# Second attention of a two-layer transformer block: routing in single parts, joins behind the state, and an earlier last root

**Trace summary.** How to read it: one execution, slowest core, us unless ns; L and a number is a source line. 1 busy time by engine, 2 the same in 40 slices (tenths; PEclk the granted TensorE clock), 3 DMA queues, 4 the chain that set the end, 5 groups by cost and what they waited for, 6 DMA issues and landing times.

```text
span 1013.8 us, 22330 instructions
## 1 busy us (share of the span) xinstructions
PE 866.2 (85%) x7923; PEld 768.6 (76%) x7923; DVE 693.8 (68%) x1800; ACT 568.5 (56%) x1184; POOL 619.8 (61%) x607
## 2 busy tenths in 40 slices
PE   4799899899798897976887979977689999998982
PEld 4688788798788887864665656655489999997982
DVE  6878877855566886592788797787455656666764
ACT  4755654343555547455866666654256666655550
POOL 2256767666016665474776767884777777565554
PEclk9999999999799999897998998997889999999997
DMA  9699961131678887561111111112737777798985
GB/s 269 216 407 395 394 255 48 45 87 51 214 239 270 274 266 217 176 216 58 36 36 28 35 33 37 41 45 69 276 115 257 259 266 264 242 312 317 305 300 153
DMA packets 130510, 190.67 MB, mean 188 GB/s; under 512 B 15872, under 2 KB 85504, under 8 KB 130272
## 3 DMA queue, kind: packets, MB, share of 16 engines
q1 hardware_dynamic: 95520, 139.90, 40.7%
q0 software_dynamic: 16832, 34.77, 10.7%
q10 hardware_dynamic: 18048, 14.58, 4.8%
HBM read 110.47 MB, written 80.84 MB: 189 GB/s over the span
## 4 chain that ended last, share of the span: by engine, by line
PE 51%; DVE 15%; ACT 8%; DMA 8%; SPq 7%; issue 7%; POOL 4%; ACTq 0%; DVEq 0%; POOLq 0%
PE pair L824 9%; DMA ex_stage<-in_experts 6%; PE pair L691 3%; PE pair L771 3%; PE pair L770 3%; PE pair L772 3%; PE pair L918 3%; ACT a_rows L1535 3%; PE pair L941 2%; POOL sent L1837 2%; PE pair L801 2%; PE pair L611 2%; PE pair L869 2%; SPq L490 2%; PE pair L949 2%
## 5 line engine op out<-in xcount | busy, mean ns | idle before, releaser
L1837 POOL DMA_INDIRECT sent<-a_rows,slot x224 | 221.2, 988 | 100.1 <-issue 53.6
L1848 POOL DMA_INDIRECT ex_joined<-outs,slot x128 | 130.5, 1019 | 128.3 <-PE pair L763 81.0
L1934 POOL DMA_INDIRECT back<-ex_tile_out,address x142 | 152.6, 1074 | 77.9 <-DVE ex_tile_out L1367 40.1
L1653 ACT ACTIVATE ex_w_hi<-ex_stage 128x768 fp32r<-128x768 f32 (+1 forms) x72 | 67.8, 942 | 153.8 <-DMA ex_stage<-in_experts 144.1
L770 PE MATMUL pair<-ex_x_hi,ex_w_hi 128*128 128x256 f32 x497 | 148.8, 299 | 0.2
L1319 DVE TENSOR_TENSOR ex_w_lo<-ex_stage,ex_w_hi 128x768 fp32r<-128x768 f32 (+1 forms) x72 | 77.6, 1078 | 102.8 <-ACT ex_w_hi L1653 102.7
L771 PE MATMUL pair<-ex_x_lo,ex_w_hi 128*128 128x256 f32 x497 | 142.4, 286 | 0.0
L772 PE MATMUL pair<-ex_x_hi,ex_w_lo 128*128 128x256 f32 x497 | 142.2, 286 | 0.0
L824 PE MATMUL pair<-ex_stage,ex_hid 128*128 128x128 f32 x1136 | 132.5, 275 | 0.0
L824 PEld LDWEIGHTS pair<-ex_stage,ex_hid 128*128 128x128 f32 x1136 | 129.9, 192 | 0.0
L1678 ACT ACTIVATE ex_hid<-pair,ex_stage 128x256 f32<-128x256 f32 x284 | 107.4, 496 | 0.5 <-PE pair L772 0.4
(11 more groups left out here) (239 smaller groups left out, 2086.4 us busy)
## 6 DMA issues: line engine op xcount, KB each, us to landing
ex_stage<-in_experts SPq DMA_DIRECT2D x72, 578.0 KB
outs<-v_heads SPq DMA_DIRECT2D x8, 4352.0 KB, 33.7
ex_stage<-in_experts SPq DMA_DIRECT2D x72, 320.0 KB
ex_tile_in<-sent SPq DMA_DIRECT2D x72, 128.0 KB
outs<-ex_tile_out SPq DMA_DIRECT2D x71, 128.0 KB, 2.4
ex_joined<-back ACTq DMA_DIRECT2D x16, 512.0 KB, 6.5
ex_tile_in<-sent SPq DMA_DIRECT2D x54, 132.0 KB
X<-in_x SPq DMA_DIRECT2D x16, 256.0 KB, 5.4
```

The costliest lines, as they stand in the source:

```text
L1837: pool.indirect_dma_start(out=sent[layer], out_offset=bass.IndirectOffsetOnAxis(ap=slot_i[layer][k][:, s, j:j + 1], axis=0), in_=rows[laye ...
L1848: pool.indirect_dma_start(out=joined[g % NJOIN][:, j, k, :], out_offset=None, in_=outs, in_offset=bass.IndirectOffsetOnAxis(ap=slot_i[0][k ...
L1934: pool.indirect_dma_start(out=back, out_offset=bass.IndirectOffsetOnAxis(ap=address[i % NSIDE][:, s // HALF, s % HALF:s % HALF + 1], axis= ...
```

**Old kernel.**

| what | value |
|---|---|
| time, median of 3 runs | 1013.43 us |
| profiled execution, its own time | 1015.37 us |
| its span, first to last instruction | 1013.8 us |
| mean granted TensorE clock | 0.949 |
| busy share of the span: PE, VectorE, ScalarE, GpSimd | 85%, 68%, 56%, 61% |
| first query operation of the second attention on VectorE | 465.60 us |
| second expert stage | from about 738 us to the end |

**Reference program.**

```python
xn = _layernorm(x)                      # layer 0: linear attention, SiLU experts, one shared expert
x = x + attention0(xn) + experts0(xn)
xn = _layernorm(x)                      # layer 1
# attention1, 8 heads of 16:
q, k = elu(xn @ Wq.T + bq), elu(xn @ Wk.T + bk); u, v = silu(...), silu(...)
energy = (q @ k.T) * tril(ones)         # in each sequence and head
out = u * rms_norm(energy @ v, scale) @ Wo.T + bo
# experts1: softmax of xn @ w_router.T, top two, weights made to sum to one
experts = gelu(xn @ w1[e] + b1[e]) @ w2[e] + b2[e]
x = x + out + sum_of_two(weight * experts)
```

**Modification.** The parts of the routing of layer 1 are spread over other steps and slots, and the order of tiles is cut into three parts. Groups 8, 9 and 10 are joined one step sooner; a join stands behind the state product instead of ahead of it. The last root stands ahead of GpSimd's transfers of its step. The first expert tile's split stands inside the last attention step but one. SyncE writes the padding of layer 1 behind the loads of the first four expert tiles. In the second expert stage the final additions come ahead of the next split, and one wait comes behind the bias addition.

```diff
 STATS = ({...},
-         {n - 5: (n,) for n in range(8, 16)})
+         {2: (8,), 3: (9,), 4: (10,), **{n - 5: (n,) for n in range(11, 16)}})
-RANKS = ({...}, {1: 0, 6: 1, 10: 2, 14: 3})
-TABLE = (14, 16)
+RANKS = ({...}, {1: 0, 6: 1, 12: 2, 14: 3})
+TABLE = (14, 17)
 ROUTE = (
...
-    {5: (1, ("", "a", "b", "c")), 6: (1, ("d", "e", "f", "")), 7: (1, ("", "g", "h", "")),
-     9: (2, ("", "a", "b", "c")), 10: (2, ("d", "e", "f", "")), 11: (2, ("", "g", "h", "")),
-     13: (3, ("", "a", "b", "c")), 14: (3, ("d", "e", "f", "")), 15: (3, ("", "g", "h", "i")), 16: (3, ("j", "", "", ""))},
+    {5: ((1, 1, "a"), (2, 1, "b"), (3, 1, "c")), 6: ((0, 1, "d"),), 7: ((2, 1, "e"),), 8: ((2, 1, "f"),), 9: ((2, 1, "g"),), 10: ((3, 1, "h"),),
+     11: ((1, 2, "a"), (2, 2, "b"), (3, 2, "c")), 12: ((0, 2, "d"), (1, 2, "e"), (2, 2, "f")),
+     13: ((0, 2, "g"), (1, 2, "h"), (2, 3, "ab"), (3, 3, "c")), 14: ((0, 3, "d"), (1, 3, "e"), (2, 3, "f")),
+     15: ((2, 3, "i"), (3, 3, "k")), 16: ((0, 3, "g"), (2, 3, "h"), (3, 3, "l")), 17: ((0, 3, "j"),)},
 )
@@ SyncE @@
...
+                if layer == 0:
+                    fill_tails(layer)
...
                 for n in range(NTILES):
                     i = layer * NTILES + n
+                    if layer == 1 and n == NIN:
+                        fill_tails(layer)
@@ VectorE: order_of_tiles ("i") becomes tiles_begun ("i", to the maximum with full_f),
@@ order_of_tiles ("k", to the mask of each tile's place), rows_of_tiles ("l", the rest)
...
@@ VectorE, weigh1 @@
-                dve.wait_ge(down_done, i + 1)
                 own(dve.tensor_tensor(b2o[:], b2, bo1[:].unsqueeze(1).to_broadcast([P, 2, C]), ALU.add))
                 k = halves(n)
+                dve.wait_ge(down_done, i + 1)
@@ VectorE, a step of the second attention @@
                 if new:
                     units1(g)
                 route(1, step, 1)
+                if new:
+                    state1(g)
                 for n in STATS[1].get(step, ()):
                     collect0(n, 0)
                     collect0(n, 1)
-                if new:
-                    state1(g)
-                for n in STATS[1].get(step, ()):
                     statistics(1, n)
                 route(1, step, 2)
+                if step == NG + LEAD + 1:
+                    split_weights(1, 0)
+                    split_rows(1, 0, 4)
                 if last:
                     inverse_rms(y)
...
@@ VectorE, second expert stage @@
-            split_weights(1, 0)
-            split_rows(1, 0, 4)
             for n in range(NTILES + 1):
                 if n >= 2:
                     weigh1(n - 2)
+                if n in LAST_ADD:
+                    collect1(LAST_ADD[n])
...
-                if n in LAST_ADD:
-                    collect1(LAST_ADD[n])
@@ GpSimd, a step of the second attention @@
+                if last and not old:
+                    roots(y)
                 transfer(0)
                 transfer(1)
...
-                if last:
+                if last and old:
                     roots(y)
                 transfer(4)
```

More of the change, by code:

```diff
@@ L82 @@
           {1: (0, 1, 2, 3), 3: (4, 5), 4: (6, 7), **{n - 3: (n,) for n in range(8, 16)}})
-RANKS = ({3 * i + 3: i for i in range(4)}, {1: 0, 6: 1, 10: 2, 14: 3})
-TABLE = (14, 16)
+RANKS = ({3 * i + 3: i for i in range(4)}, {1: 0, 6: 1, 12: 2, 14: 3})
+TABLE = (14, 17)
 ROUTE = (
-    {**{3 * i + 2: (i, ("a", "b", "", "c")) for i in range(4)}, **{3 * i + 3: (i, ("d", "e", "f", "")) for i in range(4)},
-     **{3 * i + 4: (i, ("g", "h", "", "")) for i in range(3)}, 13: (3, ("g", "h", "", "i")), 14: (3, ("", "j", "", ""))},
[3 rows of a table removed]
+    {**{3 * i + 2: ((0, i, "a"), (1, i, "b"), (3, i, "c")) for i in range(4)},
+     **{3 * i + 3: ((0, i, "d"), (1, i, "e"), (2, i, "f")) for i in range(4)},
+     **{3 * i + 4: ((0, i, "g"), (1, i, "h")) for i in range(3)},
[5 rows of a table added]
 )
-NO_ROUTE = (0, ("", "", "", ""))
 SENDS = ({4: ((0, 0, 9),), 5: ((0, 9, 18),), 6: ((0, 18, 27),), 7: ((0, 27, 32), (1, 0, 4)), 8: ((1, 4, 13),), 9: ((1, 13, 22),),
@@ L504, in sync_program, with fill_tails @@
                 sp.dma_start(empty[:, n:n + 17, :], flat(flat_heads(v_heads[1])[:, 0:GT, :]).unsqueeze(1).to_broadcast([P, 17, 4 * C])).then_inc(empty_dma, 16)
+            def fill_tails(layer):
+                sp.wait_ge(padding_dma, 16)
+                for e in range(E):
+                    r = sp.value_load(starts_i[layer][0:1, e:e + 1], min_val=0, max_val=DUMMY - SLOTS)
+                    sp.dma_start(sent[layer][bass.ds(r, SLOTS), :].rearrange("(p s) c -> p s c", p=P),
+                                 padding[e * SLOTS:(e + 1) * SLOTS, 0:(C, ROW)[layer]].rearrange("(p s) c -> p s c", p=P)).then_inc(tails_dma, 16)
             places = []
@@ L1133, in row_gates, with tiles_begun @@
                     dve.tensor_tensor(rows[layer][s][:, :, GATE + 1], p2[:], sl2[:], ALU.mult).then_inc(placed, 1)
-            def order_of_tiles(layer, s):
+            def tiles_begun(layer, s):
                 regions = const("regions").unsqueeze(1)
-                number = const("number")
-                begin, mine, end, part = (c[:] for c in cells)
                 begun = tiles_f[:, 1:, :]
@@ L1153, in order_of_tiles @@
                     own(dve.tensor_tensor(begun, begun, full_f[:].unsqueeze(1).to_broadcast([P, NG + 1, E]), ALU.max))
+            def order_of_tiles(layer, s):
+                regions = const("regions").unsqueeze(1)
+                begin, mine, end = (c[:] for c in cells[0:3])
+                begun = tiles_f[:, 1:, :]
                 dve.tensor_reduce(tiles_sum[:], tiles_f[:, 0:NG + 1, :], AX, ALU.add)
@@ L1161, in order_of_tiles, with rows_of_tiles @@
                 dve.scalar_tensor_tensor(begin, begin, float(SLOTS), regions.to_broadcast([P, NG + 1, E]), ALU.mult, ALU.add)
-                own(dve.tensor_scalar(past[:, 1:], flat(end), number, None, ALU.is_le))
+                own(dve.tensor_scalar(past[:, 1:], flat(end), const("number"), None, ALU.is_le))
                 own(dve.tensor_tensor(flat(mine), past[:, 0:(NG + 1) * E], past[:, 1:], ALU.subtract))
+            def rows_of_tiles(layer, s):
+                number = const("number")
+                begin, mine, end, part = (c[:] for c in cells)
                 own(dve.tensor_tensor(part, mine, begin, ALU.mult))
@@ L1185, in vector_program @@
             routing = {"a": first_choice, "b": without_first, "c": second_choice, "d": read_ranks, "e": scan_ranks,
-                       "f": slots, "g": probabilities, "h": row_gates, "i": order_of_tiles, "j": tile_table}
+                       "f": slots, "g": probabilities, "h": row_gates, "i": tiles_begun, "k": order_of_tiles, "l": rows_of_tiles, "j": tile_table}
             def route(layer, step, slot):
-                s, names = ROUTE[layer].get(step, NO_ROUTE)
-                for name in names[slot]:
-                    routing[name](layer, s)
+                for where, s, names in ROUTE[layer].get(step, ()):
+                    for name in names if where == slot else "":
+                        routing[name](layer, s)
             dve.memset(ones_bf[:], 1.0)
@@ L1640, in scalar_program @@
                     columns(0, groups[1], 0)
-                s, names = ROUTE[0].get(step, NO_ROUTE)
-                if any("b" in n for n in names):
-                    exponentials(0, s)
+                for _, s, names in ROUTE[0].get(step, ()):
+                    if "b" in names:
+                        exponentials(0, s)
             def split_weights(layer, n):
@@ L1791, in scalar_program @@
                     columns(1, n, 1 - k)
-                s, names = ROUTE[1].get(step, NO_ROUTE)
-                if any("b" in n for n in names):
-                    exponentials(1, s)
+                for _, s, names in ROUTE[1].get(step, ()):
+                    if "b" in names:
+                        exponentials(1, s)
             def store(g):
```

**Estimate beforehand.** The prediction took each second-attention step to wait for VectorE in the middle, with PE nine tenths busy in the experts behind; 20 us from the steps plus some 6 us at the end made 26 us, giving 988 us, range 979 to 1000.

**Outcome.** Change in run time: -2.8%.

The changed kernel takes 986.51 us (median of four runs, 985.36 to 987.39), beside 1012.62 us for the kernel before in the same comparison (1011.47 to 1016.01): a ratio of 0.9724 with a 95% interval of 0.9696 to 0.9752, or 26 us less. Its profiled execution spans 984.7 us.

A forecast was written before the change was run, and what follows sets the result against it.

The forecast's parts named there:

- 20 us in the steps of the second attention: Second attention: summed saving of its steps, 4.5 + 14 - 2 + 5 - 1.5 = 20 us.
- 6 us behind them: Behind the attention steps: four transfers follow GpSimd's last root, first expert remainders no longer follow the last addition; some 6 us.
- step 15: Second attention: about 4.7 us of the order of tiles stay exposed, 2.3 us go into a PE wait; 5 us saved.
- Step 5: Second attention: keeps its routing parts and loses the join, from 18.0 to about 13.5 us.
- Steps 6, 7, 9 and 10: Second attention: each keeps a join and one routing part, say 14.7 us; from 73.1 us together to 59.
- step 16: Second attention: takes 2.6 us of the order of tiles; 1.5 us given back.
- step 14: Second attention: read as a step with little beside the round, 12.8 us.
- the join ahead of the state product: Crowded second-attention step: the state product waits behind the join, which is 2.44 us long.
- steps 8, 11 and 13: Second attention: these take parts on, costing 2 us in all.
- the gain behind the steps: End of the attention: earlier last root and first expert remainders freed from the last addition, some 6 us.
- what the attention saves should reach the end: Expert stage behind the attention: PE is kept nine tenths busy, so the attention's saving should shorten the whole time.
- strongest way to slower: Last stage of 275 us: PE with fewer gaps gets a tenth less clock, costing 27 us, time 1015 us; slower 0.03.

**Why the prediction came close, and where it missed.**

The prediction was 988 us, from 20 us in the steps of the second attention and 6 us behind them; 986.5 us was measured.

**The main cause is that VectorE's side work was spread over the steps.** A step here is one round of the second attention over a group of 512 tokens. VectorE's side work in it is the join (the first layer's expert results added to X), parts of the routing, and at the end the order of tiles. In the kernel before, a join and routing parts fell together in steps 5, 6, 7, 9 and 10, and two routing parts and the order of tiles in step 15. VectorE was busy 13.3 to 15.8 us of each of the five and 18.5 us of step 15, and PE waited 13.8 us in the five for the state product's result, which VectorE reached late; in the changed kernel it waits 0.7 us there. Steps 5 to 16 went from 194.8 to 177.7 us, 17.1 of a span that shrank by 29.1. With the old routing alone put back the kernel takes 993.6 us beside 986.5; with the old routing and the old place of the join, 997.1 us (0.9833 of the kernel before, 0.9802 to 0.9865, beside 0.9724, 0.9696 to 0.9752), with steps 5 to 16 at 188.15 us. Of the 17.1 us of step time, 10.5 thus belong to the routing and the join's place together. The other 6.65 us are argued and not shown: the three joins that come one step sooner are what is left of the change in these steps, and step 5, which has no join any more, is 3.7 us shorter in every kernel that has them early, but no kernel puts them back.

**Right: the size of the crowded steps.** Step 5 was to fall from 18.0 to 13.5 us and fell to 14.3. Steps 6, 7, 9 and 10 were to take 59 us together, by the likeness to step 8, and took 58.8 instead of 73.2 (13.4 to 15.8 us each, so single steps missed both ways). In step 15, 5 us were to be saved and 6.6 were: of the order of tiles 3.0 us were left in the exposed place behind the wait for PE, not 4.7, and 1.65 us of the difference are three additions that GpSimd held up before (last section). In step 16, 1.5 us were to be given back and none were: it takes 14.55 us instead of 14.65, for VectorE was busy 4.3 us more with the parts that came in, but PE, at a granted clock of 1.00 instead of 0.81, was busy 2.1 us less.

One reading behind these sums is off. The prediction took step 14 for one with little beside the round, at 12.8 us; it holds three routing parts. So parts without a join cost little in the kernel before (12.8 to 13.8 us in steps 11, 13 and 14, 12.8 in step 12 with none), a join alone made 14.1 us, and only both together made 17 to 19 us.

**Half right: why they fell.** The prediction named the join ahead of the state product as what holds the step, beside the crowding, and gave no part to the clock. The wait is as it said, but the join's place matters only while the routing is crowded: beside the old routing it costs 5.7 us of step time, and with the join alone put back ahead of the state the kernel takes 986.7 us, and steps 6, 7, 9 and 10 take 57.4 us. Nor is the wait the whole price: with the old routing alone back, step 9 took 17.3 us with PE at full clock and 0.6 us of that wait, because VectorE was busy 16.0 us of it. And a good part of the gain is PE's clock, 9.8 us less of PE's busy time in steps 5 to 16. The timeline of PE in step 10 of the kernel before shows it at 1.2 GHz behind a long wait:

```profile
607.84 2.08 PE L949 MATMUL pair<-w_attn,a_uo 128*128 128x128 f32 x8 [3.28 <-DVE a_kv L1435]
609.85 1.94 PE L941 MATMUL pair<-a_en,v_heads 128*32 128x128 f32 x32
611.71 2.08 PE L869 MATMUL pair<-xT,w_attn 128*128 128x512 f32 x2
```

The same three groups in the changed kernel, at 2.4 GHz, where the last wait ahead of them was 0.44 us:

```profile
591.88 1.06 PE L957 MATMUL pair<-w_attn,a_uo 128*128 128x128 f32 x8
592.86 1.08 PE L949 MATMUL pair<-a_en,v_heads 128*32 128x128 f32 x32
593.87 1.12 PE L877 MATMUL pair<-xT,w_attn 128*128 128x512 f32 x2
```

Over steps 5 to 16 the granted clock rose from 0.91 to 0.97 and PE was busy 151.7 us instead of 161.5, with 2158 and 2168 recorded matmuls. The size came out right because the quiet steps that served as the measure ran at full clock already (a granted clock of 1.00 in steps 8, 12 and 14); the prediction did not count on that, so this part is luck. The Trainium skill, page "TensorE: Matmul & The Clock Gate", section "What's actually happening", says that a gate lets through fewer clock pulses when PE has lately been idle; this trace agrees, 2.08 us behind a wait of 3.28 us and 1.06 us where the last wait was 0.44 us.

**Missed: what steps 8, 11, 13 and 14 give back.** The prediction put 2 us on steps 8, 11 and 13 and nothing on 14. Steps 8, 11 and 13 cost 4.9 us, and step 14 another 2.5. In step 13, where five routing parts now meet, PE waits 2.40 us for the state product's result and runs at a mean clock of 0.80:

```profile
634.79 2.08 PE L957 MATMUL pair<-w_attn,a_uo 128*128 128x128 f32 x8 [2.40 <-DVE a_kv L1450]
```

It is partly chance: with only the last root put back, steps 13 and 14 ran in 15.8 and 12.8 us at full clock, and the same eight matmuls took 1.16 us behind the same wait of 2.40 us.

**Missed: that the gain behind the steps is kept.** 6 us were forecast, for the earlier last root and a first expert split that no longer follows the last addition. PE's stop of 7.6 us ahead of the first expert tile did fall away, and the stretch behind the steps is 7.9 us shorter. The two parts overlap: with only the root late PE stops for 2.85 us and the kernel takes 984.2 us, with only the split late 3.02 us and 986.4 us, with both late (and the final additions put back) 7.70 us and 990.5 us, which is not clear of the 986.5. And most of it is given back. GpSimd sends the last rows one after the other, 49.3 us behind PE's first expert matmul in the kernel before (788.5 less 739.2) and 57.3 us behind it in the changed one (771.6 less 714.2). PE arrives early at what hangs on them:

```profile
760.28 0.66 PE L771 MATMUL pair<-consts,ex_tile_in 128*128 128x128 f32 x4 [0.87 <-DVE ex_x_lo L1340]
...
768.53 0.66 PE L771 MATMUL pair<-consts,ex_tile_in 128*128 128x128 f32 x4 [1.17 <-DVE ex_x_lo L1340]
...
779.08 0.63 PE L771 MATMUL pair<-consts,ex_tile_in 128*128 128x128 f32 x4 [3.45 <-DMA ex_tile_in<-sent]
...
786.89 0.66 PE L771 MATMUL pair<-consts,a_tile_in 128*128 128x128 f32 x4 [0.75 <-DVE ex_x_lo L1340]
```

These are four waits of 6.2 us in sum, in the timeline of PE of the changed kernel; the kernel before has none there. The longest is for the load that stands behind all transfers; ahead of the others VectorE, which splits the rows, itself waited four times between 750 and 781 us, 17.9 us in sum, for buffers whose results GpSimd still had to send out, from the same queue as the rows (none in the kernel before, 1.9 us with root, first split and additions put back). So the sentence that what the attention saves should reach the end, because PE is nine tenths busy in the experts, holds for the steps and not for the end.

**Missed, to the good: the last stage itself.** The prediction left it as it was, and in spite of these four waits it took 4.2 us less. In the kernel before PE stopped three times late in the stage:

```profile
918.52 0.66 PE L763 MATMUL pair<-consts,a_tile_in 128*128 128x128 f32 x4 [2.62 <-DVE ex_x_lo L1325]
...
934.72 1.12 PE L763 MATMUL pair<-consts,ex_tile_in 128*128 128x128 f32 x4 [2.25 <-DVE ex_x_lo L1325]
...
973.61 0.66 PE L763 MATMUL pair<-consts,ex_tile_in 128*128 128x128 f32 x4 [2.57 <-DVE ex_x_lo L1325]
```

In the changed kernel 0.5 and 1.1 us are left of these 7.4. With root, first split and final additions all put back it took 990.5 us, and three waits of 1.4 us were there: that points to the place of the additions for 2 to 3 of the 7.4 us, and it was not put back alone. The late waits fell by 5.8 us and the four early ones added 6.2, so the waits do not account for the 4.2 us: PE was busy 2.8 us less with the same 2124 recorded matmuls, at a granted clock of 0.97 instead of 0.96, and the rest lies in shorter gaps. The later padding and the moved wait of the bias addition were not tried by themselves, so what they give stays open.

**The other side did not happen.** The prediction's strongest way to slower was a tenth less clock for a PE with fewer gaps in the last stage, at 27 us; the granted clock there was 0.96 before and 0.97 after.

**What to carry to other kernels.**

Where one engine does side work in a round with a matmul engine, spread the parts so that no step is much longer than the quiet ones: the quiet step is the measure of what a crowded one can become, and it holds the clock's share too. Two reorderings that shorten the same wait do not add up: here twelve steps took 182.4 us with the old routing alone, 174.6 with the old place of the join alone and 188.15 with both, beside 177.7 with neither, so test each alone and both together before either is given the credit. A stage that starts sooner gains only up to the next thing that its start does not move, here a serial queue of transfers that ended 57 us later.

**What the hardware showed.**

A small operation of VectorE on two operands in SBUF can be held until GpSimd's mask of the energies ends. In step 14 of the changed kernel one that takes 0.28 us in other steps took 1.70 us:

```profile
647.31 1.70 DVE L1099 TENSOR_TENSOR scan<-scan 128x128 f32<-128x128 f32 x1
```

and on GpSimd at the same time:

```profile
647.76 1.10 POOL L1966 TENSOR_SCALAR_AFFINE_SELECT a_en<-a_en 128x1024 f32<-128x1024 f32 x1
```

VectorE's operation ends 0.15 us behind the mask's end; spans on GpSimd are rough. Five more such operations in the changed kernel's second attention, of 0.15 to 0.33 us elsewhere, took 0.86 to 1.16 us, and each ended within 0.2 us of a mask's end. The three shifted additions in the order of tiles took 2.62 us before, beside such a mask, and 0.97 us in their new place. The Trainium skill, page "SBUF — State Buffer", section "SBUF: two separate sides", says that the two engines share one pair of ports, which an operation of VectorE with two SBUF inputs and one of GpSimd that reads SBUF hold in turn and whole; these rows agree in that the operation ends with the mask, and do not show which of the two came first, as it is recorded 0.45 us ahead of the mask. Moving VectorE's work to another step therefore also moves which operations meet a mask, by 0.5 to 1.4 us each; in the kernel with only the last root put back, the operation of the row above on VectorE took 0.28 us in the same step.
